# q's six stack transfers are issued by ScalarE instead of SyncE

## The chip, the cores and the metric

The kernel runs on the 8 cores of one Trainium2 chip. Two cores work on each batch and each hands out half of its rows; the cores exchange nothing. The metric is the device time in microseconds of the slowest core, as a median over runs.

## The reference, cut to what matters

The reference is a small decoder of two layers on x of 4 x 512 x 128: self-attention, cross-attention on a context of 77 rows, a mixture of experts, four Mamba blocks, an alignment of time series, and a feed-forward layer with ternary weights. The change lies in the first stage:

```python
q = (x @ w_q.T).reshape(B, S, N_HEAD, d)      # x: layer-normed, S = 512, N_HEAD = 16, d = 8
k = (x @ w_k.T).reshape(B, S, N_HEAD, d)
q, k = rope(q), rope(k)
scores = einsum('bqhd,bkhd->bhqk', q, k) / sqrt(d)
out = where(causal, softmax(scores), 0) @ v
```

## The kernel before

The kernel is a chain of six stages, each made of blocks. In a block every engine (TensorE, VectorE, ScalarE, GpSimd, SyncE, here also PE, DVE, ACT, POOL, SP) has its own list of instructions, ordered only by semaphores. At the end of a block all engines meet, and the next block starts after that. Everything is written out by hand in this order; there is no planner.

The scores are wanted in float32 quality from bf16 matmuls. So q and k are each cut into three bf16 parts whose sum is the float32 value: part 0 is the rounded value, part 1 the rounded remainder, part 2 what is still left. Six products of a part of q with a part of k are then summed by one matmul with a contraction of 48: six slots of 8 rows (the head dimension). The slots of q hold its parts 0, 0, 1, 1, 0, 2, those of k its parts 0, 1, 0, 1, 2, 0 (`QPART`, `KPART`).

`self_attention_inputs` (the first block) normalises x, transposes it, computes k and q (first k, then q: `items`), turns them by the rotary tables on VectorE, and makes the parts. ScalarE copies part 0 (line 278) and part 1 (line 284), VectorE makes the remainder (line 217), GpSimd part 2 (line 298). The parts lie with 128 rows (row = dimension x 16 + head), the matmul wants 8 rows by 16 heads. `Stacks.stack` (line 182) does that with DMA transfers inside the core's memory: one for each slot, so 3 for part 0, 2 for part 1 and 1 for part 2, for q and k alike. Each moves 128 pieces of 1 KB, 128 KB in all, into 8 partitions: slot n goes to partitions 8n to 8n+7. All twelve are issued by SP and increment one semaphore, `stacked`, by 16 each.

After its copies ScalarE does `early.scalar_ctx` (lines 1108 and 1111), which with TensorE (lines 1100 to 1103), VectorE (line 1124) and GpSimd (line 1117) prepares the keys and values of the cross-attention. These are the last operations of the block.

`self_attention` (the second block) begins on TensorE with `pe.wait_ge(stacked, 16 * 2 * SLOTS)`: the first score matmul (line 395) waits for all twelve transfers. VectorE begins with a wait for `keep`, a mask that SP loads first in this block (line 372). Then SP issues the 29 early loads of weights for all later stages (line 1166, 6 MB, of which `in_w` has 1 MB), and small pieces for the cross-attention. ScalarE waits for these loads in the middle of the stage (lines 1197 to 1199), GpSimd at line 1180. GpSimd places the values first (line 365). From the first score on, VectorE (maximum, line 448), ScalarE (exponential, line 529) and TensorE pass 64 units of two heads to one another.

Of the kernel before, what the change touches and what calls it, by code (L numbers as in the profile page):

```python
# [33 lines left out]
H, HD = 16, 8  # L34
# [131 lines left out]
class Stacks:  # L166
# [7 lines left out]
        self.vpad = chip.sb(ctx, "s_vpad", [P, ST, H * (D + HD)])  # L174
        self.stacked = chip.sem("s_stacked")

    def stack(self, sp, which, part):

        parts, to, slots = ((self.qparts, self.qs, QPART), (self.kparts, self.ks, KPART))[which]
        for n in range(SLOTS):  # L180
            if slots[n] == part:
                sp.dma_start(to[n * HD:(n + 1) * HD, 0, :, :], parts[:, part, :]).then_inc(self.stacked, 16)


def self_attention_inputs(chip, stacks, qstack_src, kstack_src, values):

    nc, dram, bank = chip.nc, chip.dram, chip.bank
    with ExitStack() as ctx:
        xn = chip.sb(ctx, "a_xn", [P, NT, D])
        xnt = chip.sb(ctx, "a_xnt", [P, TOK])  # L190
        names = ("wk", "wk_swap", "wq", "wq_swap", "wv")
        w = {n: chip.sb(ctx, "a_" + n, [D, D]) for n in names}
        cos, sin = chip.sb(ctx, "a_cos", [P, S]), chip.sb(ctx, "a_sin", [P, S])
        prod_cos, prod_sin = chip.sb(ctx, "a_pc", [P, 2, S]), chip.sb(ctx, "a_ps", [P, 2, S])
        turned, rest = chip.sb(ctx, "a_turned", [P, 2, S]), chip.sb(ctx, "a_rest", [P, 2, S])
        ln = LayerNorm(chip, ctx, "a_ln", chip.x, xn)
        x_here, w_here = chip.sem("a_x_here"), chip.sem("a_w_here")
        t_done, xnt_ready = chip.sem("a_t_done"), chip.sem("a_xnt_ready")
        qk_done, qk_read = chip.sem("a_qk_done"), chip.sem("a_qk_read")
        v_done = chip.sem("a_v_done")  # L200
        prods, turned_ready = chip.sem("a_prods"), chip.sem("a_turned_ready")
        part1, rest_ready = chip.sem("a_part1"), chip.sem("a_rest_ready")
        part2, part3 = chip.sem("a_part2"), chip.sem("a_part3")
        v_out = chip.sem("a_v_out")

        items = [(b, which) for b in range(B) for which in (1, 0)]

        def remainder(v, n):

            b, which = items[n]  # L210
            parts = kstack_src if which else qstack_src
            v.wait_ge(part1, n + 1)
            v.wait_ge(turned_ready, n + 1)
            if n >= 2:
                v.wait_ge(part2, n - 1)
                v.wait_ge(part3, n - 1)
            v.tensor_tensor(rest[:, n % 2, :], turned[:, n % 2, :], parts[:, 0, b * S:(b + 1) * S],
                            ALU.subtract).then_inc(rest_ready, 1)

        early = chip.early  # L220
        with nc.Block() as block:
            @block.sync
            def _(sp):
                sp.dma_start(chip.x[:], dram["x"].rearrange("b (t p) d -> p (b t) d", p=P)).then_inc(x_here, 16)
                sp.dma_start(chip.ident[:], dram["ident"][:, :]).then_inc(w_here, 16)
                for n in names:
                    sp.dma_start(w[n][:], dram[n][:, :]).then_inc(w_here, 16)
                sp.dma_start(cos[:], dram["rope_cos"][:, :]).then_inc(w_here, 16)
                sp.dma_start(sin[:], dram["rope_sin"][:, :]).then_inc(w_here, 16)
                early.load_ctx(sp)  # L230

                ready = (part1, part2, part3)
                for which, part in ((1, 0), (0, 0), (1, 1), (1, 2), (0, 1), (0, 2)):
                    sp.wait_ge(ready[part], items.index((0, which)) + 1)
                    stacks.stack(sp, which, part)

            @block.vector
            def _(v):

                v.wait_ge(x_here, 16)  # L240
                ln.vector(v)

                v.wait_ge(w_here, 16 * 8)
                for n, (b, which) in enumerate(items):

                    v.wait_ge(qk_done, n + 1)
                    s = n % 2
                    if n >= 2:
                        v.wait_ge(turned_ready, n - 1)
                    v.tensor_tensor(prod_cos[:, s, :], bank[:, 4 + 2 * which, :], cos[:], ALU.mult).then_inc(prods, 1)  # L250
                    v.tensor_tensor(prod_sin[:, s, :], bank[:, 5 + 2 * which, :], sin[:], ALU.mult)\
                        .then_inc(qk_read, 1)

                    v.wait_ge(prods, n + 1)
                    v.wait_ge(qk_read, n + 1)
                    if n >= 2:

                        v.wait_ge(part1, n - 1)
                        v.wait_ge(rest_ready, n - 1)
                    v.tensor_tensor(turned[:, s, :], prod_cos[:, s, :], prod_sin[:, s, :], ALU.add)\  # L260
                        .then_inc(turned_ready, 1)
                    if n >= 1:
                        remainder(v, n - 1)
                remainder(v, len(items) - 1)
                early.vector_ctx(v)

            @block.scalar
            def _(a):
                ln.scalar(a)
                for g in range(B):  # L270
                    a.wait_ge(t_done, g + 1)
                    a.activation(xnt[:, g * S:(g + 1) * S], bank[:, g, :], ACT.Copy).then_inc(xnt_ready, 1)
                for n, (b, which) in enumerate(items):
                    parts = kstack_src if which else qstack_src
                    cols = slice(b * S, (b + 1) * S)

                    a.wait_ge(turned_ready, n + 1)
                    a.activation(parts[:, 0, cols], turned[:, n % 2, :], ACT.Copy).then_inc(part1, 1)
                    if not which:
                        a.wait_ge(v_done, b + 1)  # L280
                        a.activation(values[:, b * ST:(b + 1) * ST, :].rearrange("p t d -> p (t d)"),
                                     bank[:, b, :], ACT.Copy).then_inc(v_out, 1)
                    a.wait_ge(rest_ready, n + 1)
                    a.activation(parts[:, 1, cols], rest[:, n % 2, :], ACT.Copy).then_inc(part2, 1)
                early.scalar_ctx(a)

            @block.gpsimd
            def _(g):

                g.memset(early.vblk[:], 0.0).then_inc(early.x["zeroed"], 1)  # L290
                g.memset(stacks.vpad[:], 0.0)
                for n, (b, which) in enumerate(items):
                    parts = kstack_src if which else qstack_src
                    cols = slice(b * S, (b + 1) * S)

                    g.wait_ge(part2, n + 1)
                    g.wait_ge(rest_ready, n + 1)
                    g.tensor_tensor(parts[:, 2, cols], rest[:, n % 2, :], parts[:, 1, cols], ALU.subtract)\
                        .then_inc(part3, 1)
                early.pool_ctx(g)  # L300

            @block.tensor
            def _(pe):

                pe.wait_ge(w_here, 16 * 8)
                pe.wait_ge(ln.ready, 1)
                feature_major(pe, chip, xn, t_done)
                for b in range(B):

                    pe.wait_ge(xnt_ready, b + 1)  # L310
                    cols = xnt[:, b * S:(b + 1) * S]
                    for which in (1, 0):
                        name = ("wq", "wk")[which]
                        pe.matmul(bank[:, 4 + 2 * which, :], w[name][:], cols, start=True, stop=True)
                        pe.matmul(bank[:, 5 + 2 * which, :], w[name + "_swap"][:], cols, start=True, stop=True)\
                            .then_inc(qk_done, 1)
                    for j in range(ST):
                        last = pe.matmul(bank[:, b, j * P:(j + 1) * P], xnt[:, (b * ST + j) * P:(b * ST + j + 1) * P],
                                         w["wv"][:], start=True, stop=True)
                    last.then_inc(v_done, 1)  # L320
                early.tensor_ctx(pe)
# [2092 lines left out]
```

## Time and profile before

| what | value |
|---|---|
| median of 3 runs | 750.93 us (750.86 to 750.96) |
| profiled execution, span of the slowest core (core 2) | 751.4 us |
| spans of the 8 cores in it | 745.5 to 751.4 us |
| PE, DVE, ACT, POOL busy | 60%, 79%, 43%, 40% |
| hardware DMA queue 1 | 13731 packets, 11.01 MB |
| hardware DMA queue 10 (in the alignment stage) | 640 packets, 0.16 MB |

The page gives no other duration of the profiled execution than this span; it is 0.5 us above the median. Times in rows are microseconds from the start of the span. A DMA busy share of 1 would be all 16 DMA engines at work. "SPq" and "ACTq" are the queues of SyncE and ScalarE, where DMA transfers are issued; their durations are those of the issuing, not of the transfer.

### The profile page before, as it was taken

The numbers are of one execution on the slowest core, as the hardware profiler recorded it, in microseconds if no ns is written. First come the engines' busy times: TensorE is split into PE (matmuls) and PEld (weight loads), VectorE is DVE, ScalarE is ACT, GpSimd is POOL, SyncE is SP. The second block draws the span as 40 slices with busy tenths as digits, with TensorE's granted clock in tenths as the row PEclk, the third lists the DMA queues.
The fourth block names the chain that finished last, engine by engine and source line by source line (L and its number), as shares of the span: only waits on it lengthen the run. The fifth ranks groups of instructions, "written<-read, shape, count | busy, mean of one in ns | idle before, by whom it ended". The sixth has DMA issues, their size and how long they took to land. (4 is left out here: it accounts for less than half of the span.)

```text
span 751.4 us, 7058 instructions; the slowest of 8 cores (745.5 to 751.4 us)
## 1 busy us (share of the span) xinstructions
PE 448.3 (60%) x1742; PEld 264.8 (35%) x1742; DVE 594.8 (79%) x1182; ACT 320.0 (43%) x711; POOL 302.6 (40%) x196
## 2 busy tenths in 40 slices
PE   3139899595915857769687796758966632000222
PEld 1017678264404424426244362424523212000011
DVE  4237888376674999999999999999999847996645
ACT  1127777143235936566364673746737112000002
POOL 4300910150220683956739467494775920000100
PEclk9659999698866778867667677876766865555555
DMA  3588000000000000000000000000000000001000
GB/s 75 74 157 253 7 1 2 1 0 1 0 2 0 0 1 0 0 1 0 0 1 0 0 1 0 1 0 0 1 0 0 0 0 8 0 1 15 3 0 7
DMA packets 14411, 11.61 MB, mean 15 GB/s; under 512 B 6314, under 2 KB 12323, under 8 KB 14243
## 3 DMA queue, kind: packets, MB, share of 16 engines
q1 hardware_dynamic: 13731, 11.01, 7.2%
q10 hardware_dynamic: 640, 0.16, 0.2%
q8 instruction: 14, 0.23, 0.1%
q14 instruction: 26, 0.21, 0.1%
HBM read 8.95 MB, written 0.13 MB: 12 GB/s over the span
## 5 line engine op out<-in xcount | busy, mean ns | idle before, releaser
L1496 POOL TENSOR_TENSOR m_read<-m_state,m_c_rep 128x1024 f32<-128x1024 f32 x64 | 174.8, 2732 | 143.5 <-DVE m_state L1468 78.4
L1468 DVE TENSOR_TENSOR_SCAN m_state<-m_decay,m_inp 128x1028 f32<-128x1028 f32 x64 | 178.6, 2802 | 1.2
L1401 PE MATMUL bank<-m_read,ident 128*128 128x512 f32 x256 | 155.5, 754 | 9.0 <-POOL m_read L1496 8.9
L1433 ACT ACTIVATE m_decay<-m_dt,w_a 128x256 f32<-128x256 f32 x256 | 107.6, 496 | 32.3 <-DVE m_dt L1700 28.4
L1401 PEld LDWEIGHTS bank<-m_read,ident 128*128 128x128 f32 x256 | 59.2, 247 | 76.3 <-issue 55.2
L1452 DVE TENSOR_TENSOR m_inp<-m_u,bank 128x1024 f32<-128x1024 f32 x64 | 76.3, 1204 | 0.3
L1382 PE MATMUL bank<-m_bc,w_pick 96*128 96x256 bf16 x128 | 32.4, 347 | 69.2 <-DVE m_bc L1660 55.1
L448 DVE TENSOR_REDUCE s_top<-bank 128x1 f32<-128x512 f32 x64 | 43.9, 685 | 26.2 <-PE bank L395 25.0
L529 ACT ACTIVATE s_prob<-bank,s_shift 128x512 f32<-128x512 f32 x64 | 43.9, 687 | 35.1 <-DVE s_shift L455 35.0
L2082 PE MATMUL bank<-db_follow,db_below 77*77 77x512 f16 x2 | 1.3, 634 | 77.4 <-DVE db_follow L2025 75.3
L1382 PEld LDWEIGHTS bank<-m_bc,w_pick 96*128 96x128 bf16 x128 | 13.0, 116 | 95.8 <-DVE m_bc L1660 62.3
L426 PE MATMUL bank<-s_probt,s_vpad 128*128 128x128 f32 x320 | 42.5, 282 | 0.0
L426 PEld LDWEIGHTS bank<-s_probt,s_vpad 128*128 128x128 f32 x320 | 40.1, 199 | 0.0
L1442 ACT ACTIVATE m_c_rep<-bank 128x512 f32<-128x512 f32 x64 | 36.8, 585 | 7.2 <-POOL m_read L1496 3.6
L395 PE MATMUL bank<-s_k,s_q 48*128 48x512 bf16 x64 | 21.8, 421 | 25.0 <-DMA s_q<-qparts 22.2
L144 ACT ACT_TABLE_LOAD x7 | 9.0, 1283 | 65.0 <-PEq L63 43.5
L1563 PE MATMUL bank<-m_h_t,w_taps 128*128 128x256 f32 x128 | 35.1, 436 | 1.6 <-ACT m_h_t L1601 1.1
L1483 POOL COPY m_inp<-w_zero 128x4 f32<-128x4 f32 x32 | 33.3, 1046 | 3.7 <-SPq L1301 3.7
L1483 POOL COPY m_inp<-m_state 128x4 f32<-128x4 f32 x32 | 34.6, 1083 | 0.0
L1999 ACT ACTIVATE db_table<-bank 128x308 f32<-128x308 f32 x1 | 0.4, 427 | 80.2 <-PE bank L2086 80.2
L2006 POOL TENSOR_TENSOR db_enter<-w_column,db_diag 77x512 f32<-77x512 f32 x1 | 1.6, 1642 | 79.1 <-DVE db_diag L2018 79.1
L1388 PE MATMUL bank<-m_bc,w_pick 96*128 96x256 bf16 x128 | 32.4, 347 | 0.0
(431 smaller groups left out, 877.0 us busy)
## 6 DMA issues: line engine op xcount, KB each, us to landing
w_taps<-in_mb_conv SPq DMA_DIRECT2D x1, 2048.0 KB
w_in_w<-in_mb_in SPq DMA_DIRECT2D x1, 1024.0 KB
s_k<-kparts SPq DMA_DIRECT2D x6, 128.0 KB
s_q<-qparts SPq DMA_DIRECT2D x6, 128.0 KB
w_out_w<-in_mb_out SPq DMA_DIRECT2D x1, 512.0 KB
w_xp_w<-in_mb_xp SPq DMA_DIRECT2D x1, 384.0 KB
x_resid<-in_x SPq DMA_DIRECT2D x1, 256.0 KB, 3.5
a_cos<-in_rope_cos SPq DMA_DIRECT2D x1, 256.0 KB, 4.3
```

The lines of the kernel that those rows point to most:

```text
L426: last = pe.matmul(bank[:, 6 + qt % 2, 0:P], vpad[:, kb, h * D:(h + 1) * D], probt[:, u % 2, 2 * kb + hh, :], start=(h == 0 and kb == 0), ...
L448: v.tensor_reduce(top[:, n % 2, hh:hh + 1], bank[:, 2 * (n % 2) + hh, :], AX.X, ALU.max)\
L529: a.activation(prob[:, n % 3, hh, :], bank[:, 2 * (n % 2) + hh, :], ACT.Exp, bias=shift[:, n % 2, hh:hh + 1], scale=SCALE, accum_out=total ...
L1382: last = pe.matmul(self.rep_b(q)[:, n], m.w.pick[:, PAIR * p + n, :], m.bc[:, self.cols(k)], start=True, stop=True)
L1401: done = pe.matmul(self.chip.bank[:, 0, :], self.chip.ident[:], m.read[:, q % READS, n].rearrange("p c t -> p (c t)"), start=(p == 0 and n ...
L1433: last = a.activation(m.decay[:, q % RING, lane:lane + CH], m.dt[:, c, self.cols(k)], ACT.Exp, scale=m.w.a[:, k // CHUNKS, c, PAIR * p + n ...
L1442: a.activation(m.c_rep[:, q % RING], self.rep_c(q), ACT.Copy).then_inc(s["c_out"], 1)
L1452: v.tensor_tensor(lanes(m.inp[:, q % RING]), m.u[:, :, self.cols(k)].unsqueeze(1).broadcast_to([P, PAIR, NCH, CH]), self.rep_b(q).unsqueez ...
L1468: v.tensor_tensor_scan(m.state[:, p], m.decay[:, q % RING], m.inp[:, q % RING], 0.0, ALU.mult, ALU.add)\
L1483: g.tensor_copy(by_lane(m.inp[:, q % RING])[:, :, 0], left).then_inc(s["started"], 1)
L1496: g.tensor_tensor(m.read[:, q % READS], lanes(m.state[:, p]), m.c_rep[:, q % RING].unsqueeze(2).broadcast_to([P, PAIR, NCH, CH]), ALU.mult ...
L1563: last = pe.matmul(self.half(5, n), m.w.taps[:, layer, tap, n * P:(n + 1) * P], m.h_t[:, at + tap:at + tap + CH], start=(tap == 0), stop=( ...
```

## The change

`stack` takes the engine that issues. SyncE issues k's six transfers in the order part 0, 1, 2. ScalarE issues q's six in the same order, after its last copy of a part and ahead of `early.scalar_ctx`. The waits ahead of each part are the same as before, and so is the semaphore for which TensorE waits.

```diff
-    def stack(self, sp, which, part):
+    def stack(self, eng, which, part):
...
-                sp.dma_start(to[n * HD:(n + 1) * HD, 0, :, :], parts[:, part, :]).then_inc(self.stacked, 16)
+                eng.dma_start(to[n * HD:(n + 1) * HD, 0, :, :], parts[:, part, :]).then_inc(self.stacked, 16)
...
                 ready = (part1, part2, part3)
-                for which, part in ((1, 0), (0, 0), (1, 1), (1, 2), (0, 1), (0, 2)):
-                    sp.wait_ge(ready[part], items.index((0, which)) + 1)
-                    stacks.stack(sp, which, part)
+                for part in (0, 1, 2):
+                    sp.wait_ge(ready[part], items.index((0, 1)) + 1)
+                    stacks.stack(sp, 1, part)
...
                     a.activation(parts[:, 1, cols], rest[:, n % 2, :], ACT.Copy).then_inc(part2, 1)
+                ready = (part1, part2, part3)
+                for part in (0, 1, 2):
+                    a.wait_ge(ready[part], items.index((0, 0)) + 1)
+                    stacks.stack(a, 0, part)
                 early.scalar_ctx(a)
```

## Rows read from the trace of the kernel before

**Rows 1.** Spans and granted TensorE clock of the quickest and the slowest core.
```profile
core 0: 745.5 us, clock 0.771
...
core 2: 751.4 us, clock 0.725
```
**Rows 2.** Waits, 20 to 75 us: who waited for whom; total, times, longest.
```profile
DVE s_top L448 <- PE bank L395: 23.8, 2, 22.6
...
PE bank L395 <- DMA s_q<-qparts: 22.2, 1, 22.2
```
**Rows 3.** Timeline of SP's queue: start, duration, operation, count.
```profile
19.86 2.11 SPq L182 DMA_DIRECT2D s_k<-kparts  x3
...
23.32 1.91 SPq L182 DMA_DIRECT2D s_q<-qparts  x3
...
25.28 1.91 SPq L182 DMA_DIRECT2D s_k<-kparts  x3
...
27.23 1.91 SPq L182 DMA_DIRECT2D s_q<-qparts  x3
...
30.00 1.74 SPq L372 DMA_DIRECT2D s_keep<-in_keep  x1
```
**Rows 4.** Timeline of the other engines; in brackets idle time before, and releaser.
```profile
24.59 0.63 ACT L284 ACTIVATE qparts<-a_rest 128x512 bf16<-128x512 f32 x1 [0.81 <-DVE a_rest L217]
25.13 0.22 ACT L1108 ACTIVATE xi_ct<-bank 128x77 f32<-128x77 f32 x1
...
25.30 1.15 POOL L298 TENSOR_TENSOR qparts<-a_rest,qparts 128x512 bf16<-128x512 f32 x1 [1.29 <-ACT qparts L284]
...
25.40 0.71 PE L1102 MATMUL bank<-xi_ct,xi_wk 128*128 128x77 f32 x2 [5.05 <-ACT xi_ct L1108]
...
26.21 0.33 ACT L1111 ACTIVATE xi_kt<-bank,xi_bk 128x77 f32<-128x77 f32 x1 [0.87 <-PE bank L1102]
...
26.68 2.52 POOL L1117 TENSOR_TENSOR w_x_kblk<-xi_kt,xi_own 128x1386 f32<-128x1386 f32 x1 [0.23 <-ACT xi_kt L1111]
...
48.76 1.88 PE L395 MATMUL bank<-s_k,s_q 48*128 48x512 bf16 x4 [22.22 <-DMA s_q<-qparts]
...
49.47 0.69 DVE L448 TENSOR_REDUCE s_top<-bank 128x1 f32<-128x512 f32 x1 [22.61 <-PE bank L395]
```
**Rows 5.** Windows: length, busy by engine, PE clock, DMA share, GB/s.
```profile
21.00:24.00 3.00, 0.00 (x0) 0.00 (x0) 1.78 (x3) 1.63 (x3) 1.14 (x1) 1.00 0.50 78
24.00:32.00 8.00, 1.14 (x4) 0.76 (x4) 0.85 (x2) 1.08 (x3) 4.97 (x12) 0.57 0.56 59
33.00:43.00 10.00, 0.00 (x0) 0.00 (x0) 0.00 (x0) 0.00 (x0) 0.00 (x0) 0.50 1.04 119
44.00:48.00 4.00, 0.00 (x0) 0.00 (x0) 0.00 (x0) 0.00 (x0) 0.00 (x0) 0.50 0.56 59
49.00:70.00 21.00, 20.24 (x110) 13.52 (x108) 16.49 (x42) 14.35 (x36) 0.00 (x0) 0.76 0.94 285
...
21.00:27.00 6.00, 1.14 (x4) 0.76 (x4) 2.63 (x4) 2.71 (x6) 2.62 (x3) 0.84 0.53 68
...
21.50:22.00 0.50, 0.00 (x0) 0.00 (x0) 0.50 (x2) 0.00 (x0) 0.00 (x0) 1.00 0.46 121
22.00:22.50 0.50, 0.00 (x0) 0.00 (x0) 0.12 (x1) 0.35 (x1) 0.00 (x0) 1.00 0.66 121
```
**Rows 6.** Issuing, lines 182 and 1911: durations least/median/most in ns.
```profile
L182 SPq DMA_DIRECT2D s_q<-qparts x6: 608/608/608, 23.3 to 28.5; - x6
...
L1911 ACTq DMA_DIRECT2D d_above<-d_cost x8: 606/1174/1931, 680.8 to 690.6; - x8
```
**Rows 7.** Line 372, the transfer of keep, from issue to landing.
```profile
DMA to landing us min/median/max: 19.4/19.4/19.4
```
**Rows 8.** Timeline: the first operations that wait for the early loads.
```profile
76.77 2.35 POOL L1180 TENSOR_TENSOR w_taps<-w_in_w,w_taps 128x1024 f32<-128x1024 f32 x1 [45.47 <-DMA w_later<-in_own_later]
...
89.34 0.29 ACT L1197 ACTIVATE w_log_small<-w_log_small,w_one 128x1 f32<-128x1 f32 x1 [1.23 <-issue]
```

## The prediction, made before the changed kernel was run

> **What bounds the kernel now.** I read the spans first. The slowest core is core 2 with 751.4 us, the quickest takes 745.5 [rows 1]. The profiled execution, by its span of 751.4, stands 0.5 us above the median of 750.93, so I work on its trace and take the difference off the median. The cores exchange nothing, so what moves on every core moves the maximum.
>
> Then the waits around the change. TensorE sits idle for 22.2 us until the last of q's stack transfers has landed, and VectorE and with it the whole attention stage waits behind that [rows 2]. The first score matmul runs at 48.76 and VectorE's first maximum at 49.47 [rows 4]. No engine has anything else to do for the stage in between. From there on the six stages follow one another, and I find no wait for anything timed by the clock, so one microsecond earlier at 48.76 should be one microsecond off the end.
>
> Then what sets 48.76. SP has issued all twelve stack transfers by 29.14 (27.23 + 1.91) [rows 3]. The remaining 19.6 us are the transfers' own. They carry 12 x 131,072 bytes = 1.573 MB. While they run alone, from 24 to 32 and again from 44 to 48, the DMA moves 59 GB/s at a busy share of 0.56 and 0.56 [rows 5], and 1.573 MB at 59 GB/s is 26.7 us. That is the whole distance from the first data (near 21.5) to the last (near 48). So the stacks are limited by the rate of the transfers, and neither by SP's issuing nor by the parts being ready late. A share of 0.56 says that about half of the 16 engines work, all the time: each transfer writes eight partitions. The early weight loads that SP issues behind them from 31.8 on wait in the same queue on those eight engines and use only the other eight: between 33 and 43 the total is 119 GB/s at a share of 1.04 [rows 5], and keep, issued at 30.00, lands 19.4 us later, at 49.4, right behind the last stack [rows 3, 7].
>
> **The change part by part.** *Issuing.* An issue costs SP 0.61 us (median of q's), three take 1.91 [rows 3, 6]. k's second and third part, which today go out at 25.28 behind q's first, can go when they are ready: the three transfers end near 24.9 or earlier. As the eight engines have work queued throughout, this earlier issue gains nothing by itself.
>
> On ScalarE the six come after its last copy of a part, which ends at 24.59 + 0.63 = 25.22 [rows 4]. q's third part is ready at 25.30 + 1.15 = 26.45, sooner than ScalarE gets to it. Six issues at 0.64 are 3.8 us and end at 29.05. The nearest row of an issue on ScalarE's own queue has 0.606 least and 1.174 median [rows 6], with which it would be 7.0 us and end at 32.3. I take 0.64, as SP's stack transfers have the same shape. q's first transfer thus goes out at 25.22 and not at 23.32. The least that this can cost is zero and so it is here: k's transfers are still in the engines.
>
> *What is queued behind on ScalarE.* The copy xi_ct at 25.13 now starts at 29.05, 3.9 us later. Behind it come TensorE's two projections (25.40), xi_kt (26.21), VectorE's xi_values and GpSimd's kblk product, which ends the block today at 26.68 + 2.52 = 29.20 [rows 4]. That becomes 33.1. The next block begins 0.8 us after that, at 33.9 where it was 30.00; with the slow issue price, at 37.1. In that block SP issues keep and the 29 early loads, and GpSimd places the values. All of this is hidden as long as the last stack lands after it, which today leaves 48.7 - 30.0 = 18.7 us. If that cover went, the 3.9 us would count. The loads themselves are wanted by ScalarE at 89.34, and the last landed by 76.77 [rows 8]: 12.6 us of slack.
>
> *The shared stretch.* This decides. q's first data come about 1.7 us after its issue, as k's did (issue 19.86 [rows 3], first window with data 21.5), so at 27.0. By then 6 x 68 GB/s = 408 KB are through [rows 5], all of them k's, which leaves 378 KB of k's 786. From 27.0 the eight engines have two queues to draw on. If they serve both alike, 2 x 378 = 756 KB pass until k is done. At 59 GB/s that takes 12.8 us, as it does today with one queue.
> Is 59 GB/s what these engines can do? The rows say no: in the first microsecond, 21.5 to 22.5, the same kind of packet moved at 121 GB/s, and over 21 to 24 the mean was 78 [rows 5]. Afterwards something that the eight engines share holds them at 59. All eight write one group of eight neighbouring partitions at a time. With two queues they write two groups, mostly different ones. So the bounds of the shared stretch are 59 GB/s (12.8 us, gain nothing) and 121 GB/s (6.2 us, gain 6.6). A loss below 59 I exclude, since at 33 to 43 the loads beside the stacks added their bytes and the stacks still ended when 59 GB/s has them end. I take 78, the row nearest to a mean with several transfers entering at once: 756 KB / 78 = 9.7 us, gain 3.1.
>
> The Trainium skill, page "SBUF — State Buffer", section "Door 1: The DMA port swizzle (why [64,N] ≈ [32,N])", says that four neighbouring partitions share one port of 27.2 GB/s, and that partitions 32 apart share it too. By it one stack slot has two ports, 54.4 GB/s, beside the 59 of the trace. Going through the slots in issue order (k 0, 2, 5, 1, 3, 4; q 0, 1, 4, 2, 3, 5) about six tenths of the shared stretch would write different ports and could double, an estimate of some 4 to 5 us gained.
>
> *The tail.* When k is done (27.0 + 9.7 = 36.7) q has 786 - 378 = 408 KB left, 6.9 us at 59 GB/s. Now SP's queue holds keep (262 KB), pick and in_w (1.05 MB), which on the same eight engines come between q's packets instead of behind them. Half of their 1.32 MB, 0.66 MB, belongs to these eight. Lower bound: nothing, since the loads at 33 to 43 ran on the other eight without slowing the stacks, and the engines have room (121 against 59). Upper bound: every byte is added in full, at 285 GB/s / 16 = 17.8 GB/s for one engine [rows 5], 142 for eight: 4.6 us. I take 0.6, near the lower end, as it is the shared limit and not the engine that holds q back.
>
> *Sum.* -3.1 + 0.6 = -2.5 us: the first score matmul at 46.3, and 750.93 - 2.5 = 748.4 us. keep now lands before q's last stack and binds nothing.
>
> **The rivals.**
> *Nothing comes of a second queue (A).* The eight engines deliver 59 GB/s whatever feeds them. Then q lands when it does now, if the loads stay out of its way: 750.9. For it: the 59 holds from 24 to 48 on this core and doesn't care what else runs. Against it: the 121 at the start. By the Trainium skill, "DMA: Bandwidth & Descriptors", section "Issuing engines are not separate DMA queues", issuing from two engines saves only sequencer time, which here is off the path: its result is that of this rival.
>
> *The loads overtake q (B), the slower side.* Without a gain in the shared stretch k is done at 27.0 + 12.8 = 39.8, and q's last 408 KB then share the eight engines with keep and in_w, which today can't pass them. If the engine's time is the limit, the 0.66 MB go in between: up to +4.6 us, 755.5 at the most, 753.9 with two thirds of it. For it: the DMA's order is by queue, and keep's 19.4 us show that one queue is kept in order, while nothing keeps two in order. Against it: the engines are held back by something else than their own time. It decides as soon as the loads cost more than the shared stretch gains; with both at my values they cost a fifth of that.
>
> *Two groups of partitions really double the rate (C).* 121 GB/s: -6.6 + 0.6 = -6.0, 744.9. For it: the first microsecond. Against it: that may be the filling of buffers, and some of the slots in flight together are the same.
>
> *The moved block ends late (D).* It needs ScalarE's issues to take over 3 us each to reach 46; the slowest of the row is 1.93 [rows 6]. Under 1 in 50, and left out of the sum.
>
> **How the numbers follow.** Forecast 0.45, A 0.20, B 0.20, C 0.15. What can be told from no change is 0.2%, 1.5 us. The forecast's own range is 746.9 to 749.9 and is about nine tenths faster by more than that; C is faster wholly, B slower for nine tenths. Faster 0.45 x 0.9 + 0.15 = 0.56; slower 0.20 x 0.9 = 0.18; the same 0.26. The range reaches from 745.0, by C, to 754.2, by B with two thirds: outside remain half of C (0.08), the worst quarter of B (0.05), and some 0.07 for what I have not thought of.
>
> **What would show it.** A second hardware queue with about 770 packets more and as many fewer in the first. The six issues on ScalarE from 25.2 to 29.1; xi_ct near 29.1; keep issued at 33.9. DMA between 27 and 36 near 78 GB/s where it was 59: at 59 the shared stretch is wrong (A or B), at 110 and more it is C. From about 37 on q together with loads on the same engines, the first matmul of line 395 at 46.3; after 48.8 it is B. The time from that matmul to the end, 702.6 us today (751.4 - 48.8), should be unchanged; if it isn't, the idea that the end follows the start one to one is wrong.

## The result, and the profile after

The changed kernel is slower: a ratio of 1.0035 to the kernel before, 95% interval 1.0023 to 1.0047, from 14 executions of it and 15 of the kernel before (one more of it, in which one die's cores were some 20 us slower at a lower granted clock, isn't counted). That is +2.6 us (+1.7 to +3.5), where 2.5 us less had been forecast. In the profiled execution core 7 is the slowest with 752.8 us.

The first score matmul tells the same. Its start, as the mean over the eight cores of a profile, is 48.5 us before (48.23 to 48.76) and 51.1 after (50.63 to 51.50), 2.6 later. From there to the end a core took 696.9 to 702.6 us before and 696.8 to 701.7 after. The whole loss lies ahead of that matmul. It is still the arrival of q's stack on which it waits, as in [rows 2]. Waits of the changed kernel from 20 to 75 us:

```profile
DVE s_top L452 <- PE bank L399: 22.2, 2, 21.4
...
PE bank L399 <- DMA s_q<-qparts: 21.0, 1, 21.0
```

The timeline of core 7 of the changed kernel (start, duration, operation), which answers to [rows 3, 4]:

```profile
19.65 4.51 SPq L182 DMA_DIRECT2D s_k<-kparts  x6
...
24.03 0.63 ACT L284 ACTIVATE qparts<-a_rest 128x512 bf16<-128x512 f32 x1 [0.81 <-DVE a_rest L217]
24.04 4.64 ACTq L182 DMA_DIRECT2D s_q<-qparts  x6
...
28.73 0.24 ACT L1112 ACTIVATE xi_ct<-bank 128x77 f32<-128x77 f32 x1 [4.07 <-issue]
...
30.30 2.52 POOL L1121 TENSOR_TENSOR w_x_kblk<-xi_kt,xi_own 128x1386 f32<-128x1386 f32 x1 [4.41 <-ACT xi_kt L1115]
...
33.13 0.35 SPq L376 DMA_DIRECT2D s_keep<-in_keep  x1
...
51.12 1.89 PE L399 MATMUL bank<-s_k,s_q 48*128 48x512 bf16 x4 [20.97 <-DMA s_q<-qparts]
```

The issuing went nearly as forecast: six issues on ScalarE in 4.64 us, beginning together with the last copy of a part and not behind its end. Counted from the start of that copy (24.03 here, 24.59 in [rows 4]), xi_ct comes 4.2 us later than before and the next block 3.7 us later, and nothing on the path waited for that. What went otherwise is the transfers. The same core in windows (length, busy by engine, clock, DMA share, GB/s), which answer to [rows 5]:

```profile
24.00:32.00 8.00, 1.14 (x4) 0.76 (x4) 0.29 (x1) 1.19 (x3) 2.85 (x2) 0.50 0.59 57
34.00:43.00 9.00, 0.00 (x0) 0.00 (x0) 0.00 (x0) 0.00 (x0) 0.43 (x6) 0.50 1.11 124
43.00:50.00 7.00, 0.00 (x0) 0.00 (x0) 0.00 (x0) 0.00 (x0) 0.00 (x0) 0.50 0.88 148
```

From 24 to 32 it is 57 GB/s, where it was 59 before. The view of the DMA queues says why. The lines give packets, megabytes and share of 16 engines, for 24 to 33, then for 34 to 43, then for 43 to 50. q1 is SP's queue, q10 is ScalarE's. The counts include a few packets of 4 bytes, eight for each stack transfer:

```profile
q1 hardware_dynamic: 545, 0.53, 58.0%
...
q10 hardware_dynamic: 528, 0.51, 58.0%
q1 hardware_dynamic: 358, 0.61, 52.5%
...
q1 hardware_dynamic: 1128, 0.80, 68.2%
q10 hardware_dynamic: 250, 0.24, 20.0%
```

In the first stretch ScalarE's queue has not one packet, although its first transfer was issued at 24.04. It stands still until nearly the last of k's 768 packets has gone, near 33.3. Then it has the eight engines alone until 43, at the stacks' own pace (528 packets from 34 to 43), while the loads move, by the count of busy engines, on the other eight. From 43 on the loads come in between, and q's last 0.24 MB take the 7 us to 50, 34 GB/s. At 59 they would have taken 4.1 us.

### The profile page after: what moved, and what is told of

Same layout as the page of the kernel before. It is cut to its first block and busy times, and to the rows that moved or that the text cites. A ratio compares the mean times of both kernels' runs of the same rounds, so it can differ in the third digit from the quotient of the medians.

```text
span 752.8 us, 7058 instructions; the slowest of 8 cores (747.9 to 752.8 us)
## 1 busy us (share of the span) xinstructions
PE 428.3 (57%) x1742; PEld 254.7 (34%) x1742; DVE 596.0 (79%) x1182; ACT 319.1 (42%) x711; POOL 302.6 (40%) x196
## 5 line engine op out<-in xcount | busy, mean ns | idle before, releaser
L1405 PE MATMUL bank<-m_read,ident 128*128 128x512 f32 x256 | 143.2, 699 | 7.8 <-POOL m_read L1500 7.7
L1405 PEld LDWEIGHTS bank<-m_read,ident 128*128 128x128 f32 x256 | 55.0, 232 | 72.2 <-issue 47.5
L1386 PE MATMUL bank<-m_bc,w_pick 96*128 96x256 bf16 x128 | 30.7, 330 | 83.9 <-DVE m_bc L1664 60.1
L533 ACT ACTIVATE s_prob<-bank,s_shift 128x512 f32<-128x512 f32 x64 | 43.9, 687 | 35.9 <-DVE s_shift L459 34.4
L1446 ACT ACTIVATE m_c_rep<-bank 128x512 f32<-128x512 f32 x64 | 36.7, 585 | 7.0 <-POOL m_read L1500 3.6
L1567 PE MATMUL bank<-m_h_t,w_taps 128*128 128x256 f32 x128 | 32.4, 409 | 2.2 <-ACT m_h_t L1605 2.2
L1633 ACT ACTIVATE m_big<-m_big,w_one 128x512 f32<-128x512 f32 x8 | 5.8, 722 | 63.0 <-DVE m_big L1687 63.0
```

The lines of the kernel that those rows point to most:

```text
L533: a.activation(prob[:, n % 3, hh, :], bank[:, 2 * (n % 2) + hh, :], ACT.Exp, bias=shift[:, n % 2, hh:hh + 1], scale=SCALE, accum_out=total ...
L1386: last = pe.matmul(self.rep_b(q)[:, n], m.w.pick[:, PAIR * p + n, :], m.bc[:, self.cols(k)], start=True, stop=True)
L1405: done = pe.matmul(self.chip.bank[:, 0, :], self.chip.ident[:], m.read[:, q % READS, n].rearrange("p c t -> p (c t)"), start=(p == 0 and n ...
L1446: a.activation(m.c_rep[:, q % RING], self.rep_c(q), ACT.Copy).then_inc(s["c_out"], 1)
L1567: last = pe.matmul(self.half(5, n), m.w.taps[:, layer, tap, n * P:(n + 1) * P], m.h_t[:, at + tap:at + tap + CH], start=(tap == 0), stop=( ...
```

## The experiments

In each the first score matmul is given as the mean over the eight cores.

**1. The changed kernel, early loads held until all stacks have landed.**

```diff
                 sp.dma_start(keep[:].rearrange("p k q -> p (k q)"), chip.dram["keep"][:, :]).then_inc(keep_here, 16)
+                sp.wait_ge(stacked, 16 * 2 * SLOTS)
                 chip.early.load(sp)
```

> The changed kernel, with one edit: SP issues the 29 early loads only after all twelve stack transfers have landed (keep still goes out ahead). Theory L (the early loads, no longer behind q's transfers in one queue, come between q's last packets on the same eight DMA engines): the loads no longer meet the stacks, so the first score matmul goes from 51.2 back to about 48.5 and the kernel takes 750.9 +-0.6 us. Rival S (ScalarE's queue is itself slower or its transfers start too late): the first score matmul stays near 51 and the time near 753.5. Both expect no harm from the loads coming later, as they were wanted 12.6 us after they had landed; if the first wait for the loads now is the last to end, the time is longer and the trace shows ScalarE waiting at line 1201.

Measured: ratio 1.0000 (0.9986 to 1.0013), first score matmul at 49.3 instead of 51.1. Core 2:

```profile
49.53 1.89 PE L400 MATMUL bank<-s_k,s_q 48*128 48x512 bf16 x4 [18.45 <-DMA s_q<-qparts]
```

1.8 of the 2.6 us were the loads' passing. The slowness of ScalarE's queue is ruled out as the main cause: it is as in the changed kernel here. 0.8 us were left to explain. The late loads cost nothing that can be seen: GpSimd waits 46.7 us for the last of them, where it is 42.3 in the changed kernel, but from the first score matmul to the end it is 697.8 us as the mean of the cores, against 698.8.

**2. The control: the kernel before with the same edit.**

> The control: the kernel before with the same edit (early loads issued only when all stacks have landed). In one queue the loads stand behind the stacks on the eight engines anyway, and the other eight cost them nothing by theory L: first score matmul at 48.5 as before, 750.9 +-0.8 us. If the loads on the other eight engines slowed the stacks after all, it starts earlier, by up to 2 us. If late loads cost something of their own, it shows here as a longer time and has to be taken off the other run.

Measured: 0.9990 (0.9976 to 1.0004), first score matmul at 48.2 instead of 48.5. In one queue the loads cost the stacks 0.3 us at the most, and coming late costs them nothing.

**3. One queue, but k's six transfers ahead of q's.**

```diff
-                for which, part in ((1, 0), (0, 0), (1, 1), (1, 2), (0, 1), (0, 2)):
+                for which, part in ((1, 0), (1, 1), (1, 2), (0, 0), (0, 1), (0, 2)):
```

> The kernel before with one edit: SP issues all six of k's transfers and then all six of q's, the order of the changed kernel, in one queue. Theory L (the loss comes of the second queue, which lets the early loads past q's last packets): in one queue nothing can overtake, so the first score matmul is where it was, 48.5 +-0.5, and the time 750.9 +-0.7 us. Rival O (the order of the twelve transfers gives the slower rate, 57 GB/s in the changed kernel from 24 to 32 against 59 before): 24 to 32 shows 57 GB/s, the first score matmul comes 0.8 us or more late, 751.7 us or more.

Measured: 1.0006 (0.9993 to 1.0020), first score matmul at 49.1. On core 3 of this run, windows 24 to 32 and 44 to 48, then the first score matmul:

```profile
24.00:32.00 8.00, 1.14 (x4) 0.76 (x4) 0.29 (x1) 0.94 (x3) 4.96 (x11) 0.50 0.58 57
44.00:48.00 4.00, 0.00 (x0) 0.00 (x0) 0.00 (x0) 0.00 (x0) 0.00 (x0) 0.50 0.58 59
```
```profile
48.83 1.89 PE L395 MATMUL bank<-s_k,s_q 48*128 48x512 bf16 x4 [23.02 <-DMA s_q<-qparts]
```

The order alone gives the 57 GB/s and 0.6 us of delay, so both theories hold, each for a part. The time can't tell 0.6 us from nothing, the matmul's start can: it is later on each of the eight cores, by 0.4 to 0.9 us.

The packets show where the 0.6 us lie. Take the time from a transfer's first packet to that of the next one, 128 packets of 1 KB each, as the mean of eight cores. In the kernel before, it is 2.15 to 2.24 us for every transfer but the first and the last. With k first, it is 2.48 for k's slot 1, right behind slot 5, and 2.54 for q's slot 0, right behind k's slot 4; all others, again without the first and the last, stay at 2.15 to 2.26. These two slots follow one that lies four slots, 32 partitions, away. The changed kernel has the first of the two as well (2.49).

The 2.6 us are thus 0.6 for the order (48.5 to 49.1), 0.2 for what remains in run 1, where keep can still pass q (its part wasn't measured apart), and 1.8 for the other loads.

**4. The changed kernel with three more transfers of k.** Are two queues ever served together? The extra transfers write rows 48 to 71 of k's stack, which the matmul doesn't read (the stack is made larger and the wait ahead of the matmul counts three more; these lines aren't shown).

```diff
                     stacks.stack(sp, 1, part)
+                    for n in range(3 if part == 0 else 0):
+                        to = stacks.ks[(SLOTS + n) * HD:(SLOTS + n + 1) * HD, 0, :, :]
+                        sp.dma_start(to, stacks.kparts[:, 0, :]).then_inc(stacks.stacked, 16)
```

> The changed kernel with three more transfers of k's part 0 in SP's queue, issued behind its part 0 into rows 48 to 71 of k's stack, which nothing reads (nine transfers of k, 144 packets of 1 KB for each of the eight engines, six of q). In the changed kernel q's queue stood still until k's was empty, at 33.3, though it had been filled from 26. Theory D (an engine finishes what stands in the first queue before it turns to the second): q's first packets move when the ninth of k is through, 9 x 131 KB at 58 GB/s after 21.5, so near 41.5, and the trace shows no stretch with both. Rival F (an engine takes a limited stock from one queue, then alternates; k's 54 packets left at 26 were within it, q's stock ended at 43.5 after some 68 packets): q begins before k is through, near 35, and both move together from there. First score matmul near 57.5 or later by either.

Measured (one execution, whose time of 774.3 us isn't used): q's first packets at 34 and the first score matmul at 55.2, earlier than the 57.5 that both theories had. The queues of core 5 for 26 to 33.5, then for 35 to 40:

```profile
q1 hardware_dynamic: 479, 0.46, 58.5%
...
q1 hardware_dynamic: 542, 0.70, 70.1%
q10 hardware_dynamic: 264, 0.25, 27.9%
```

And its windows:

```profile
24.00:33.00 9.00, 1.14 (x4) 0.77 (x4) 0.50 (x2) 1.19 (x3) 2.75 (x2) 0.52 0.58 61
35.00:40.00 5.00, 0.00 (x0) 0.00 (x0) 0.00 (x0) 0.00 (x0) 0.54 (x7) 0.50 0.98 190
```

Theory F holds. An engine turns to the second queue with some 40 of k's 144 packets still to go. The packets one by one say how long it takes. k's first packet came 1.4 us after its issue, so q's was due near 25.7. By then the eight engines had moved 311 of k's packets; when q's first packet went, 814. That is 63 for each engine (62 to 64 on the eight cores). In the changed kernel the first load packet, on the other eight engines, goes at 34.1, when q has moved 36 packets, and the loads hold q up from 532 on, at 43.0: 62 for each (61 to 63 on the eight cores). In run 1 keep waits in the same way, on core 2 from 81 to 565: 60 (59 to 63). So a newly filled queue waits while an engine works off some 60 packets of 1 KB that it has from the other; from then on both take turns. In all three cases the packets went at nearly the same rate, near 58 GB/s, so a count of 60 and a time of 8 to 9 us can't be told apart.

And where they take turns, the rate doubles. From 35 to 40 the list of packets has 249 of 1 KB in SP's queue and 248 in ScalarE's, 0.51 MB in 5 us: 102 GB/s of stacks alone, against 59 (92 to 102 on the eight cores). The rest of the 190 are loads. The gain forecast for the shared stretch exists; the changed kernel has no such stretch. When q's first transfer was due there, 398 to 459 of k's packets were left, 50 to 57 for each engine, less than one waiting stock.

**5. Rows spread by six.** What holds eight engines at 59 GB/s? Slot n goes to rows n, n+6, ..., n+42, for q and k alike, which leaves the matmul's sum as it is.

```diff
-                sp.dma_start(to[n * HD:(n + 1) * HD, 0, :, :], parts[:, part, :]).then_inc(self.stacked, 16)
+                sp.dma_start(to[n:SLOTS * HD:SLOTS, 0, :, :], parts[:, part, :]).then_inc(self.stacked, 16)
```

In the kernel before:

> The kernel before, with slot n of the stacks on rows n, n+6, ..., n+42 and not on rows 8n to 8n+7, for q and k alike (the matmul's sum over 48 rows is the same in another order). Theory P (eight engines writing eight neighbouring partitions share something that gives 59 GB/s in all): the eight writes now lie in seven different groups of four and the rate rises to 100 GB/s or more, so the stacks take under 16 us and the last lands at 36 to 41; first score matmul 8 to 12 us earlier, 739 to 743 us. Rival E (an engine moves 7.4 GB/s from memory of the core to memory of the core, whatever the rows): 59 GB/s, first score matmul at 48.5, 750.9 us.

Measured: 0.9854 (0.9830 to 0.9878), 11 us less; first score matmul at 35.9. Core 5, windows 22 to 24 and 26 to 30, then the matmul:

```profile
22.00:24.00 2.00, 0.00 (x0) 0.00 (x0) 1.22 (x1) 1.23 (x3) 1.16 (x1) 0.82 0.48 143
26.00:30.00 4.00, 0.00 (x0) 0.00 (x0) 0.29 (x1) 0.00 (x0) 3.05 (x4) 0.50 0.54 138
```
```profile
35.78 1.89 PE L395 MATMUL bank<-s_k,s_q 48*128 48x512 bf16 x4 [9.80 <-DMA s_q<-qparts]
```

At nearly the same busy share (0.54, before 0.56) the DMA moves 138 GB/s and not 59, and only the rows written have changed. Theory P stands, rival E falls: 59 GB/s is the limit of eight neighbouring partitions. The Trainium skill, page "SBUF — State Buffer", section "Door 1: The DMA port swizzle (why [64,N] ≈ [32,N])", has four neighbouring partitions on one port of 27.2 GB/s; an estimate from that is 54.4 GB/s for eight neighbours. The 57 to 59 of the trace lie a little above it, and the measurement decides.

In the changed kernel:

> The changed kernel with the same spread of rows. Theory P: as in the kernel before, but the next block and with it keep starts 3 us later (33.1) and the first score matmul can't be before keep has landed and the block has begun; the loads that could overtake q come when little of q is left: 739 to 745 us, no faster than the other spread version. Rival E: as the changed kernel, 753.5 us.

Measured: 0.9813 (0.9790 to 0.9836); first score matmul at 34.2. Now the late block is felt: the stacks land when it begins, and VectorE's first maximum waits for keep, issued at 33.98 and 2.7 us on the way. Core 4:

```profile
33.98 0.35 SPq L376 DMA_DIRECT2D s_keep<-in_keep  x1
...
34.65 1.88 PE L399 MATMUL bank<-s_k,s_q 48*128 48x512 bf16 x4 [3.64 <-DMA s_q<-qparts]
...
36.74 0.69 DVE L452 TENSOR_REDUCE s_top<-bank 128x1 f32<-128x512 f32 x1 [5.40 <-DMA s_keep<-in_keep]
```

It was not expected to be better than the one-queue version; its interval (0.9790 to 0.9836) and the other's (0.9830 to 0.9878) touch, and which is better I leave open.

**6. Spread rows, loads held, one queue.**

> The kernel before with the spread rows and with the early loads held until all stacks have landed. In the spread version the rate fell from 134 to 104 and 93 KB packets a microsecond when the loads began on the other eight engines at 31. If that is what the loads cost, the stacks now keep 140 GB/s to the end, the first score matmul goes from 35.9 to 34.0 and the time from 739.9 to 738 us. If the fall has another cause, 739.9 us.

Measured: 0.9825 (0.9803 to 0.9846), first score matmul at 35.4 instead of 35.9. Half a microsecond of the expected 1.9; the intervals with and without the wait overlap. What slows q's last packets there beyond the loads wasn't found.

**7. Rows by four.** Slots 0 to 3 on every fourth row, slots 4 and 5 on every second row from 32 on.

```diff
+                rows = slice(n, 4 * HD, 4) if n < 4 else slice(4 * HD + n - 4, SLOTS * HD, 2)
-                sp.dma_start(to[n:SLOTS * HD:SLOTS, 0, :, :], parts[:, part, :]).then_inc(self.stacked, 16)
+                sp.dma_start(to[rows, 0, :, :], parts[:, part, :]).then_inc(self.stacked, 16)
```

One queue, loads held:

> As the run before, but slots 0 to 3 on rows n, n+4, ..., n+28, and slots 4 and 5 on every second row from 32. Theory P (rate by the number of different groups of four rows, modulo 32, that eight engines write): slots 0 to 3 write eight groups and go at the engines' own 170 GB/s or more, slots 4 and 5 write four groups, half as many, and go at about 110: 1.573 MB in 10.9 us, no faster than the spread by six, 738 us. Rival: if slots 4 and 5 are no slower than the others, the number of groups was not the limit but their being neighbours, and it is up to 2 us faster.

Measured: 0.9806 (0.9784 to 0.9827), first score matmul at 34.1, where it was 35.4 with rows by six in run 6; the intervals of the two times overlap. The rival looks better than theory P here: from a transfer's first packet to the next one's, slot 4 takes 0.87 and 0.94 us, and slots 0 to 3, without the first transfers, 0.73 to 1.05 with a mean of 0.89. The 110 GB/s that the theory has for slot 4 would be 1.2 us. As the eight engines don't run in step, such a time mixes neighbouring transfers, so this isn't settled.

The changed kernel with these rows:

> The changed kernel (q's transfers on ScalarE) with slots 0 to 3 on every fourth row and slots 4 and 5 on every second row from 32. Theory P: q's last stack lands at or a little before the second block begins (33.1 to 34), so the first score matmul comes at 33.5 +-0.5, where the spread by six had 34.2; from here the block's own end is the limit, 736.5 +-0.7 us. If q's issuing (last one at 29.0) or the loads still matter, it is no better than 737.0.

Measured: 0.9811 (0.9792 to 0.9830), first score matmul at 34.1; VectorE again waits for keep until 36.7, so the quicker rows are lost there. The kernel before with these rows, loads not held:

> The kernel before (one queue, mixed order) with the same rows and the loads not held. Against the run with held loads (first score matmul 33.8, 0.9806 of before) it says what holding the loads is worth when the stacks are quick: nothing by theory L, as q and the loads share a queue and q's packets stand ahead; 0.5 to 2 us slower if loads on the other eight engines take something from the stacks, as the fall from 134 to 104 packets a microsecond at 31 in the spread by six suggests. It also says if the second queue is needed for the best version: by theory it isn't.

Measured: 0.9800 (0.9781 to 0.9819), 737.33 us as a median, first score matmul at 33.7. Core 3, window and timeline:

```profile
26.00:30.00 4.00, 0.00 (x0) 0.00 (x0) 0.28 (x1) 0.00 (x0) 3.31 (x5) 0.50 0.55 145
```
```profile
33.54 1.89 PE L396 MATMUL bank<-s_k,s_q 48*128 48x512 bf16 x4 [7.59 <-DMA s_q<-qparts]
...
34.26 0.69 DVE L449 TENSOR_REDUCE s_top<-bank 128x1 f32<-128x512 f32 x1 [7.98 <-PE bank L396]
```

Holding the loads brings nothing, and neither does the second queue. The three versions with rows by four can't be told apart. The last is the simplest of them: one queue, two lines changed from the kernel before, 2.0% faster than it.

## Why the prediction was wrong, step by step

*What bounds the kernel* held: the transfers' rate sets the first score matmul, and the end follows it one to one within the scatter (2.6 us there and 2.6 in the ratio; in the last version of run 7, 14.8 and 15.0). One reading in it was off: the last data don't come near 48. The stacks' last packet starts at 46.8 on the core shown, and TensorE is released 1.9 us later.

*Issuing, and what is queued behind it* held: 4.64 us for six issues against 3.8 forecast, the next block 3.7 us later against 3.9, both covered.

*The shared stretch* is the step that failed. It took for granted that "if they serve both alike, 2 x 378 = 756 KB pass until k is done". They served k alone until k was nearly gone, and 3.1 us of gain became nothing. The trace of before held no place where one queue is filled behind another's full one, so this was a rule taken over, not read. The Trainium skill, page "DMA: Bandwidth & Descriptors", section "Queues, rings and completion order", says that an engine goes round robin between its queues, a packet at a time; that picture lay behind the step. What it calls a packet is a group of descriptors, typically 9 to 17 and at most 64, and not one 1 KB packet of the profile. Run 4 shows alternation only after some 60 packets of 1 KB. That two queues in alternation give well over 59 GB/s, the other half of the step, run 4 bears out (102 GB/s, more than the 78 taken), and run 5 shows what the limit is. The estimate of 4 to 5 us beside it comes to 3.8 by its own figures, six tenths of 12.8 us at twice the rate.

*The order of the transfers* was taken as worth nothing ("this earlier issue gains nothing by itself"). It costs 0.6 us. With k first, two transfers in a row lie 32 partitions apart twice over: slots 5 and 1, then 4 and 0. In the old order that never happens. These are the two transfers that take 0.3 us more each in run 3, which is the 0.6 us. By the section of the Trainium skill on the port swizzle, page "SBUF — State Buffer", which the prediction cites, partitions 32 apart share a port, and the trace agrees.

*The tail* had the right mechanism and was too small. I took 0.6 us from bounds of 0 and 4.6. The loads cost 1.8, and 2.0 if what run 1 leaves is keep's. The reason given for the low end, that the shared limit and not the engine holds q back, didn't hold in this stretch: q fell to 34 GB/s there. So the sum of -3.1 + 0.6 should have been 0 + 2.0, and 0.6 for the order.

*The rivals.* The outcome is B: no gain in the shared stretch, loads ahead of q's last packets, slower. It had a chance of 0.20 and a price up to 4.6 us. Only its timing was different: the loads were kept back by q's waiting stock until 43, so that they met q's last 0.24 MB and not all of the remaining 408 KB. With two thirds of its price it comes to 754.0; the 753.9 and 754.2 in the text both mean that. Rival A had the rate right and the loads wrong. By the Trainium skill, page "DMA: Bandwidth & Descriptors", section "Issuing engines are not separate DMA queues", two issuing engines save only sequencer time. The trace of the changed kernel agrees for the rate (57 GB/s). Run 4 doesn't, with 102 GB/s where both queues were served, and there the measurement decides. The loss is of another kind: which transfers stand ahead of which.

## What to carry to other kernels

A queue is also an order. Transfers that the path waits for, put in a queue of their own, lose the place that they had ahead of bulk loads in the common one; look for what is issued next in the other queue before splitting, and hold it or leave them together. When a DMA is at a constant rate with the engines all busy, look at which partitions it writes: here, rows in another order were worth 2.0%, and the choice of queue at best nothing.

## What the runs showed of the hardware

- A queue filled while another still has packets on the same engines stands still for some 60 packets of 1 KB for each engine (59 to 64, three cases on eight cores each; 8 to 9 us at this rate), then the two alternate.
- Eight engines writing eight neighbouring partitions reach 57 to 60 GB/s. From 26 to 30, in one queue, they reach 127 to 143 on rows six apart and 142 to 163 on rows by four, over the eight cores. With two queues in alternation, each writing eight neighbouring rows, it is 92 to 102.
- A transfer that writes partitions 32 away from those of the one ahead of it takes 2.5 us and not 2.2 (run 3).
- Loads beside the stacks are slow as well: from 33 to 43 all sixteen engines moved 119 GB/s together [rows 5], some 60 of it loads, where half of the 285 that all sixteen later reached would be 142. Beside stacks on rows six apart it was 70 to 122 (run 5, from 31 to 33, eight cores). That the writes to neighbouring rows cause it is inferred, not shown.
